# Routing arithmetic of an attention-plus-experts kernel cut into small VectorE pieces and spread over the slots of the last two batches' turns

## What was changed

Each function of the routing is divided in pieces, and `routing(b, g, slot)` calls them one by one behind the maxima of a slot. The choice of the two best experts for the first ten of twelve tiles goes to the batch before the last. `first_ranks` moves from turn 3 to turn 2 of the last batch (counted from 0), `pairs` into turn 7, where it stands before the turn's own first probability transposes. The row statistics of the batch before are divided too. The lane and block tables and the row numbers compared with them become bf16. Behind the turns, `read_pairs` comes first on VectorE, and its part that makes `choice` and `to_token` becomes `read_choices`; the last attention output goes behind the transposes of the first expert block. `slot_hi` of the first expert's second half moves from turn 6 to the tail. The late part of the routing uses the same pieces. The functions not shown (`count_order`, `order_places`, `order_list`, `early_blocks`, `early_starts`, `early_ends`, `early_places`, `rows_picked`, `rows_chosen`, `row_blocks`, `read_choices`) hold the lines of the old functions, cut apart.

```diff
+        if b == LAST and g in (2, 3, 5, 6, 7):
+            return {2: ("r", 0, 0), 3: ("v", b, 1), 5: ("t", b - 1, 0), 6: ("l", b - 1, 0), 7: ("p", 0, 0)}[g]
         if g in (1, 2):
             return "kv"[g - 1], b, 1
         if g in (3, 4, 6) and b < LAST:
             return {3: "x", 4: "k", 6: "v"}[g], b + 1, 0
         if g in (5, 7) and b > 0:
             return {5: "t", 7: "l"}[g], b - 1, 0
-        if (b, g) == (LAST, 3):
-            return "r", 0, 0
...
+            elif what == "p":
+                rt["pairs"](pe, 0)
...
         output(LAST, KV_HEADS - 2)
-        rt["pairs"](pe, 0)
         prob_transposes(LAST, KV_HEADS - 1, 3)
         values(LAST, KV_HEADS - 1)
-        output(LAST, KV_HEADS - 1)
+
+        def last_output():
+            output(LAST, KV_HEADS - 1)
+
+        return last_output
...
             exponentials(b, g, 2)
+            exponentials(b, g, 3)
+            if (b, g) == (LAST, 7):
+                rt["lane_codes_scaled"](act, 0)
+            copy_probs(b, g, 0)
             if (b, g) == (LAST, 6):
                 rt["slot_hi"](act, 0, 0)
-                rt["slot_hi"](act, 0, 1)
-            if (b, g) == (LAST, 7):
-                rt["lane_codes_scaled"](act, 0)
-            exponentials(b, g, 3)
-            copy_probs(b, g, 0)
...
         copy_probs(LAST, KV_HEADS - 1, 2)
+        rt["slot_hi"](act, 0, 1)
         copy_probs(LAST, KV_HEADS - 1, 3)
...
+            routing(b, g, 0)
...
-            if b == LAST:
-                routing(g)
...
-        def routing(g):
-
-            if g == 0:
-                rt["choose"](dve, 0, 0)
-            if g == 1:
-                rt["choose"](dve, 0, 1)
+        def routing(b, g, slot):
+
+            if b == LAST - 1:
+                routing_before(g, slot)
+            if b == LAST:
+                routing_last(g, slot)
+
+        def routing_before(g, slot):
+
+            if (g, slot) == (1, 1):
+                rt["find_best"](dve, 0, 0)
+            if (g, slot) == (1, 2):
+                rt["find_code"](dve, 0, 0)
+            if (g, slot) == (2, 2):
+                rt["mark_hot"](dve, 0, 0)
+            if (g, slot) == (4, 1):
+                rt["find_best"](dve, 0, 1)
+            if (g, slot) == (4, 2):
+                rt["find_code"](dve, 0, 1)
+            if (g, slot) == (6, 1):
+                rt["mark_hot"](dve, 0, 1)
+            if (g, slot) == (6, 2):
                 rt["both"](dve, 0)
-            if g == 4:
-                rt["order_experts"](dve)
-            if g == 5:
+
+        def routing_last(g, slot):
+
+            if (g, slot) == (0, 1):
+                rt["find_best"](dve, 1, 0)
+                rt["find_code"](dve, 1, 0)
+            if (g, slot) == (0, 2):
+                rt["mark_hot"](dve, 1, 0)
+                rt["find_best"](dve, 1, 1)
+            if (g, slot) == (0, 3):
+                rt["find_code"](dve, 1, 1)
+                rt["mark_hot"](dve, 1, 1)
+            if (g, slot) == (1, 1):
+                rt["both"](dve, 1)
+            if (g, slot) == (2, 1):
+                rt["row_stats"](dve, LAST - 1)
+            if (g, slot) == (2, 2):
+                rt["row_moments"](dve, LAST - 1)
+            if (g, slot) == (2, 3):
+                rt["row_newton"](dve, 0, 1)
+            if (g, slot) == (3, 1):
+                rt["count_order"](dve)
+            if (g, slot) == (3, 2):
+                rt["order_places"](dve)
+            if (g, slot) == (3, 3):
+                rt["order_list"](dve)
+            if (g, slot) == (4, 0):
+                rt["row_newton"](dve, 1, 2)
+            if (g, slot) == (4, 1):
+                rt["row_newton"](dve, 2, 3)
+            if (g, slot) == (4, 2):
+                rt["row_normalise"](dve, LAST - 1)
+            if (g, slot) == (4, 3):
+                rt["early_blocks"](dve)
+            if (g, slot) == (5, 0):
                 rt["early_starts"](dve)
+            if (g, slot) == (5, 1):
                 rt["choice_weights"](dve, 0)
-            if g == 6:
-                rt["early_rows"](dve)
-                rt["early_codes"](dve)
-                rt["lane_codes"](dve, 0, 0)
-            if g == 7:
-                rt["lane_codes"](dve, 0, 1)
-                rt["early_owners"](dve)
-                rt["slot_lo"](dve, 0, 0)
-                rt["slot_lo"](dve, 0, 1)
+            if (g, slot) == (5, 2):
+                rt["early_ends"](dve)
+            if (g, slot) == (5, 3):
+                rt["early_places"](dve)
+            if (g, slot) == (6, 0):
+                rt["rows_picked"](dve, 0)
+            if (g, slot) == (6, 1):
+                rt["rows_chosen"](dve, 0)
+                rt["row_lanes"](dve, 0)
+            if (g, slot) == (6, 2):
+                rt["row_blocks"](dve, 0)
+                rt["block_hots"](dve, 0, 0)
+            if (g, slot) == (6, 3):
+                rt["block_hots"](dve, 0, 1)
+                rt["group_codes"](dve, 0, 0)
+            if (g, slot) == (7, 0):
+                rt["group_codes"](dve, 0, 1)
+                rt["lane_codes"](dve, 0, 0, 0)
+            if (g, slot) == (7, 1):
+                rt["lane_codes"](dve, 0, 0, 1)
+            if (g, slot) == (7, 2):
+                rt["lane_codes"](dve, 0, 1, 0)
+            if (g, slot) == (7, 3):
+                rt["lane_codes"](dve, 0, 1, 1)
...
         batches(turn)
+        rt["read_pairs"](dve, 0)
+        inverses(LAST, KV_HEADS - 1, 3)
         out_lo(LAST, KV_HEADS - 2)
-        inverses(LAST, KV_HEADS - 1, 3)
-        rt["read_logits"](dve, LAST - 1)
-        rt["read_pairs"](dve, 0)
+        rt["read_choices"](dve, 0)
+        rt["owners_of"](dve, 0)
+        rt["slot_lo"](dve, 0, 0)
+        rt["slot_lo"](dve, 0, 1)
         out_lo(LAST, KV_HEADS - 1)
-        add_out(LAST)
+
+        def last_add():
+            add_out(LAST)
+
+        return last_add
...
-    row_block = sb("row_block", [P, 2, TILES])
-    row_lane = sb("row_lane", [P, 2, TILES])
+    row_block = sb("row_block", [P, 2, TILES], BF16)
+    row_lane = sb("row_lane", [P, 2, TILES], BF16)
+    lanes_16 = sb("lanes_16", [P, P], BF16)
+    starts_16 = sb("starts_16", [P, BLOCKS], BF16)
...
+    def choice_tiles(step):
+
+        return (slice(0, FT - TT), slice(FT - TT, FT), slice(FT, TILES))[step]
...
-        if part == 0:
-            pe.wait_ge(logits_read, LAST)
-        pe.wait_ge(lane_hot_done, (2, 4)[part])
+        pe.wait_ge(lane_hot_done, (4, 8)[part])
...
-    def choose(dve, part, c):
-
-        tiles = tiles_of(part)
+    def find_best(dve, step, c):
+
+        tiles = choice_tiles(step)
         n = range(TILES)[tiles]
         if c == 0:
             dve.wait_ge(logits_read, n[-1] // TT + 1)
...
             scores = others[:, tiles, :]
             wait_own(dve, nc.vector.scalar_tensor_tensor(out=scores, in0=hot[:, 0, tiles, :], scalar=-3e38,
                                                          in1=logits[:, tiles, :], op0=ALU.mult, op1=ALU.add))
-        same = equal[:, tiles, :]
         wait_own(dve, nc.vector.tensor_reduce(best[:, c, tiles], scores, AX.X, ALU.max))
+
+    def find_code(dve, step, c):
+
+        tiles = choice_tiles(step)
+        scores, same = (logits, others)[c][:, tiles, :], equal[:, tiles, :]
         wait_own(dve, nc.vector.tensor_tensor(same, scores, spread(best[:, c, tiles], EXPERTS), ALU.is_equal))
         wait_own(dve, nc.vector.tensor_tensor(same, same, rev[:, tiles, :], ALU.mult))
         wait_own(dve, nc.vector.tensor_reduce(code[:, tiles], same, AX.X, ALU.max))
+
+    def mark_hot(dve, step, c):
+
+        tiles = choice_tiles(step)
         wait_own(dve, nc.vector.tensor_tensor(hot[:, c, tiles, :], rev[:, tiles, :], spread(code[:, tiles], EXPERTS),
                                               ALU.is_equal))
 
...
-        rows_chosen(dve, tiles)
-        row_lanes(dve, 0)
-
-    def block_hots(dve, part):
+
+    def block_hots(dve, part, c):
 
         first, n = columns_of(part)
         count = (FT, TILES)[part]
-        for c in range(2):
-            blocks_line = starts[:, first:first + n, 0].rearrange("p (o b) -> p o b", o=1).to_broadcast([P, count, n])
-            ins = nc.vector.tensor_tensor(block_codes[:, c, 0:count, 1, 0:n], blocks_line,
-                                          spread(row_block[:, c, 0:count], n), ALU.is_equal)
-        wait_own(dve, ins)
-
-    def group_codes(dve, part):
+        blocks_line = starts_16[:, first:first + n].rearrange("p (o b) -> p o b", o=1).to_broadcast([P, count, n])
+        wait_own(dve, nc.vector.tensor_tensor(block_codes[:, c, 0:count, 1, 0:n], blocks_line,
+                                              spread(row_block[:, c, 0:count], n), ALU.is_equal))
+
+    def group_codes(dve, part, c):
 
         n = columns_of(part)[1]
         count = (FT, TILES)[part]
-        for c in range(2):
-            ins = nc.vector.tensor_tensor(block_codes[:, c, 0:count, 0, 0:n], block_codes[:, c, 0:count, 1, 0:n],
```

(77 more changed lines are left out.)

50 lines of the change are left out of this document (27 added, 23 removed).

## The computation

```python
x = x + attn(layernorm(x))      # x: 8 x 256 x 256; 32 query heads, 8 key/value heads of 64, rope, causal softmax
h = layernorm(x)
logits = einsum('bsd,de->bse', h, gate)                  # 8 experts
top_w, top_i = top_k(logits, 2); top_w = softmax(top_w)
inter = silu(h @ w0[e]) * (h @ w1[e])                    # 256 -> 512
out = x + sum over the two chosen e of top_w[e] * (inter @ wo[e])   # 512 -> 256
```

## The kernel as it stood

| | |
|---|---|
| median of the runs | 823.74 us |
| the profiled execution | 824.96 us, its span 823.0 us |
| mean granted TensorE clock | 0.976 |
| PE, PEld busy | 759.4 us (92%), 646.7 us (79%) |
| DVE, ACT, POOL busy | 509.8 us (62%), 479.9 us (58%), 420.8 us (51%) |
| chain that ended last | PE 76%, DVE 11%, ACT 5%, issue 4%, DMA 2% |
| PE busy from 440 to 500 us | 59.41 of 60 us, granted clock 1.00 |
| PE busy from 540 to 580 us | 29.75 of 40 us, granted clock 0.70 to 1.00 |
| PE busy from 580 to 600 us | 11.36 of 20 us |
| PE busy from 660 to 820 us | 150.47 of 160 us |

### One profiled run, no edit

The page is one execution under the profiler, slowest core; times in us unless marked ns, Lnnn a source line. Parts: engine busy times, 40 slices in busy tenths (PEclk is TensorE's granted clock), DMA queues, the critical chain, the costliest instruction groups (busy, mean ns, idle before and its releaser), DMA issues.

```text
span 823.0 us, 19373 instructions
## 1 busy us (share of the span) xinstructions
PE 759.4 (92%) x5952; PEld 646.7 (79%) x5952; DVE 509.8 (62%) x2098; ACT 479.9 (58%) x1537; POOL 420.8 (51%) x674
## 2 busy tenths in 40 slices
PE   3689999999999999999999999986598999999994
PEld 2578887988888888889888888875477778888883
DVE  5788677767666757757766767776545754333331
ACT  2477876776777777677677777656244442222220
POOL 0456664656565555556465665542314454555442
PEclk9899999999999999999999999988999999999998
DMA  6432122212202302131221221218832222222330
GB/s 195 141 113 94 51 74 61 65 40 66 75 31 61 78 32 65 42 72 42 64 69 41 65 72 33 53 43 295 292 115 44 45 49 46 47 41 45 53 51 6
DMA packets 52851, 61.05 MB, mean 74 GB/s; under 512 B 10544, under 2 KB 45616, under 8 KB 52752
## 3 DMA queue, kind: packets, MB, share of 16 engines
q1 hardware_dynamic: 45264, 50.46, 21.1%
q0 software_dynamic: 7488, 9.36, 6.7%
HBM read 26.21 MB, written 9.32 MB: 43 GB/s over the span
## 4 chain that ended last, share of the span: by engine, by line
PE 76%; DVE 11%; ACT 5%; issue 4%; DMA 2%; SPq 1%; POOL 0%; POOLq 0%; DVEq 0%; ACTq 0%
PE h L1505 13%; PE projected L379 10%; PE attn_out L524 10%; PE probsT L484 9%; PE scores L471 8%; PE yb L1524 8%; PE heads_out L503 5%; PE projected L400 3%; PE heads_out L506 2%; PE tg L1515 2%; PE projected L357 2%; ACT exps L596 2%; ACT exps L594 1%; DMA raw<-w_attn 1%; PE tx L1497 1%
## 5 line engine op out<-in xcount | busy, mean ns | idle before, releaser
L898 POOL TENSOR_SCALAR probs<-exps,inv_sums 128x128 f32<-128x128 f32 x256 | 97.9, 382 | 227.8 <-DVE inv_sums L729 180.9
L603 ACT COPY pT<-probsT 128x384 f32<-128x384 f32 x256 | 121.7, 476 | 85.2 <-PE probsT L484 85.1
L484 PE MATMUL probsT<-identity,probs 128*128 128x128 f32 x768 | 132.1, 282 | 13.3 <-ACT pT L603 12.4
L594 ACT ACTIVATE exps<-masked,neg_max 128x128 f32<-128x128 f32 x256 | 102.8, 402 | 61.2 <-DVE neg_max L723 61.1
L596 ACT ACTIVATE exps<-masked,neg_max 128x256 f32<-128x256 f32 x256 | 127.2, 497 | 0.0
L899 POOL TENSOR_SCALAR probs<-exps,inv_sums 128x256 f32<-128x256 f32 x256 | 123.0, 480 | 0.0
L1715 POOL DMA_INDIRECT out<-y,to_token x39 | 61.9, 1586 | 110.8 <-DVE y L1645 90.8
L379 PE MATMUL projected<-xT_hi,w 128*128 128x256 f32 x512 | 112.7, 301 | 5.9 <-DVE k_sin L711 3.6
L1505 PE MATMUL h<-experts_w,xsT_hi 128*128 x312 | 108.9, 431 | 4.7 <-issue 3.3
L484 PEld LDWEIGHTS probsT<-identity,probs 128*128 128x128 f32 x768 | 88.9, 143 | 27.5 <-POOL probs L899 15.5
L723 DVE CUSTOM_DVE_ANT_0 masked<-scores,tables 128x256 f32<-128x256 f32 x256 | 107.5, 420 | 0.2 <-issue 0.2
(11 more groups left out here) (179 smaller groups left out, 1627.5 us busy)
## 6 DMA issues: line engine op xcount, KB each, us to landing
qT<-rotated SPq DMA_DIRECT2D x256, 64.0 KB, 2.1
kT<-k_cos SPq DMA_DIRECT2D x64, 128.0 KB, 3.3
experts_w<-w_in SPq DMA_DIRECT2D x16, 512.0 KB, 5.8
raw<-w_attn SPq DMA_DIRECT2D x20, 256.0 KB, 3.2
experts_w_out<-w_out SPq DMA_DIRECT2D x8, 512.0 KB, 7.1
out<-x_all SPq DMA_DIRECT2D x8, 256.0 KB, 2.3
xn_rows<-raw SPq DMA_DIRECT2D x8, 256.0 KB, 3.3
x_all<-x SPq DMA_DIRECT2D x1, 1792.0 KB, 11.4
```

Of the source, the lines that this page charges most:

```text
L484: mm = nc.tensor.transpose(p_bank[:, at:at + P], probs[:, h, at:at + P], ident[:, :])
L594: nc.scalar.activation(exps[:, h, 0:P], masked[:, h, 0:P], ACT.Exp, bias=neg_max[:, h, 0:1], scale=-1.0, accum_out=sums[:, h, 0:1])
L603: nc.scalar.copy(pT[:, n % 2, h, :], p_bank[:, 0:3 * P]).then_inc(pT_done, 1)
L898: nc.gpsimd.tensor_scalar(probs[:, h, 0:P], exps[:, h, 0:P], inv_sums[:, h, 0:1], 1.0, ALU.mult, ALU.mult)
```

## Forecast, written ahead of the run

The prediction took the last batch as bound not by TensorE but by routing lumps delaying the next turn's maxima, then a waiting chain through the gather. Savings of 6 + 3 + 1.5, about 10.5 us, gave 813.2 us, range 807.5 to 818.5.

## Timing with the edit

New time over old: 0.984, so faster.

The changed kernel takes 810.33 us (median of four runs, 808.83 to 811.46) against 824.00 us before in the same comparison: a ratio of 0.984 with a 95% interval of 0.982 to 0.985, that is 13.7 us less. The profiled execution took 808.83 us, with a span of 807.0 us, at the quick end of the four; so the two traces lie 16.0 us apart and not 13.7.

The account below looks back on a forecast made before the run.

Parts of the forecast that it names:

- the two places named: Last batch: turns 4 to 6, to give 6 us, and the chain behind the turns up to the first expert matmul, 3 us.
- A lump at a turn's end holds up the next turn's first maxima: Last batch: routing lumped at a turn's end delays the next turn's first maxima and everything behind; turns 4 to 6 took 10.6, 10.0, 12.4 us.
- Turns 4 to 6 at about 9.0 us each, 6 us gained: Last batch: with routing pieces in the waits, these three turns take 27 us instead of 33.0, saving 6 us.
- Turns 0 to 3 about even: Last batch: these turns may give another 0.5 us, which the ten tiles chosen a batch earlier take back.
- The gather 6 us sooner, of which 3 count: Behind the last batch's turns: pairs in turn 7 start the gather some 6 us sooner against the turns; 3 us taken.
- The transposes held back by the pairs eat some of it: Last turn: its transposes now stand behind the pair matmuls, one reason only 3 of the gather's 6 us count.
- 1.5 us of clock: Last batch and first expert matmuls: less idleness should spare part of the half clock, saving 1.5 us.
- The way to the other side, 827 us: Pieces delay the batch before, pairs hold back turn 7's transposes, gather lands late among weight loads: 827 us; slower, chance 0.04.

## Review

### Why the prediction was right

The forecast was 813.2 us, with 807.5 to 818.5 us as its range; the kernel takes 810.3 us, against 824.0 before. Direction and mechanism held, and the two places named gave the gain. The main cause of the 13.7 us is that the routing no longer holds up VectorE in turns 4 to 6 of the last batch: from the first maxima of turn 4 to those of turn 7 they took 33.0 us and take 23.7. The second is the tail behind the turns, 26.0 us from turn 7's first maxima to the first expert matmul, now 20.8; and the first expert block ran 2.1 us faster at a better clock.

In part the number is luck. These three terms gave 16.7 us between the two profiled runs, where the forecast had 10.5. Two losses that its sum put at about nothing brought the total nearer to it: 0.9 to 1.9 us in the seventh batch and 0.4 to 2.0 us in turns 0 to 3.

- **A lump at a turn's end holds up the next turn's first maxima.** Right. The changed kernel with its pieces gathered again in one lump per turn took 27.4 us for the three turns, 3.7 more, and 22.3 us from turn 7 to the first expert matmul, 1.5 more: 5.2 us, and 813.8 us as the median. With the lumps in their old turns as well (order in turn 4 rather than 3, half of the lane table in 6 rather than 7) the three turns took 31.25 us, another 3.8, but the stretch behind them 19.5, 2.8 less; the median was 815.6 us, with runs from 810.1 to 818.0. So the slots give 5.2 us up to the first expert matmul, and the choice of turn 1.1, which the times do not show. Of the last 1.8 us, to the 33.0 of before, 1.1 are in turn 5. There the kernel before ran at half clock behind a wait of 3.1 us (0.50 from 550 to 555 us; the 0.70 to 1.00 given for the second half of the last batch are means over longer stretches), and the other profile kept its clock behind a wait of 2.95 us. That 1.1 us is therefore not shown to come from the placing of the pieces.
- **Turns 4 to 6 at about 9.0 us each, 6 us gained.** This is the term that was mis-sized: 7.9 us each, 9.3 us gained. The forecast took 8.6 us, worked out from 60 us in which TensorE was nearly always busy, and added to it. The same three turns of the seventh batch took 24.9 us before, 8.3 each. In turns 4 and 6 of the last batch TensorE also has no key or value projection to make: it ran 210 matmuls in the three turns where the seventh batch had 230, and was busy for 18.8 of 20 us from 540 to 560 us.
- **Turns 0 to 3 about even.** Nearly right in the profiled pair (0.4 us lost). What was not seen: row moments stand ahead of rope in turn 2, TensorE waits 1.8 us, and in six of eight profiles of kernels with these turns the granted clock fell behind it, for 1.6 us more. The profiled run of the changed kernel had neither this fall nor the longer seventh batch, which may be part of why the profiled pair lies 16.0 us apart and the medians 13.7. How much each accounts for is not shown: the six batches ahead, with nearly the same program, alone took 430.5 to 435.0 us from profile to profile.
- **The gather 6 us sooner, of which 3 count.** It is issued 11.9 us behind turn 7's first maxima rather than 17.0, 5.1 sooner, and the tail gave 5.3. With the whole old tail put back the kernel took 816.6 us, and 26.05 us from turn 7 to the first expert matmul, as before the change, so this gain does not come from the turns. Putting the pair matmuls alone back cost 3.5 us there (813.5 us); putting the last attention output back ahead of the first expert transposes cost 2.5 (813.1 us). The second was not in the sum at all: it fills the 2.6 us in which the first block is prepared.
- **The transposes held back by the pairs eat some of it.** TensorE does stand 2.0 us ahead of the pair matmuls. Yet taking 1.4 us of that wait away moved the first expert matmul by nothing (20.9 us), since the gather then took 7.5 us instead of 6.3. With five weight loads made later as well, the gather landed in 4.8 us and the first expert matmul came 18.1 us behind turn 7.
- **1.5 us of clock.** 2.1 us in the first expert block alone, and the 1.1 us of turn 5.
- **The way to the other side, 827 us.** Its parts exist and are small: the seventh batch lost 0.9 us in the profiled pair and 1.9 in most profiles, the transposes wait, the gather is slowed by the loads. None came near the gain.
- **Smaller tables.** Not in the forecast, and worth nothing measurable: with float32 tables the kernel took 810.9 us.

### What to carry to other kernels

When side work is added to a pipeline of several engines, look at what stands right behind it on its engine: 3 us behind the last inversions delay everything that the next turn's first maxima release, while the same 3 us in four pieces fall into waits. Spread it over the slots of a turn, and over turns by what each still has room for, and count what the stretch behind then pays: here the slots gave 5.2 us up to the first expert matmul, while the choice of turn gave 3.8 us within the turns and lost 2.8 behind them. Behind the last turn, order each engine's list by what starts the longest latency (here the gather), and keep one piece of independent matmul work to put under it.

A wait that the trace names is worth its length only if nothing else ends just behind it. Here 1.4 us taken off one wait went to the gather, and of 2.6 us won with a quicker gather 1.7 went to the stretch behind, where a scatter and a later gather met the moved loads.

### What the runs showed of the hardware

A small operation of VectorE can take nearly as long as a GpSimd instruction beside it. From the timelines of the changed kernel, GpSimd and then VectorE in turn 2:

```profile
522.54 1.28 POOL L967 TENSOR_TENSOR k_cos<-k_cos,k_sin 128x512 f32<-128x512 f32 x1
...
526.00 1.28 POOL L962 TENSOR_TENSOR rotated<-by_cos,by_sin 128x512 f32<-128x512 f32 x1 [0.25 <-DVE by_sin L705]
```

```profile
522.85 0.99 DVE L1262 TENSOR_SCALAR newton<-moments 128x2 f32<-128x2 f32 x1
523.88 0.17 DVE L1263 TENSOR_SCALAR newton<-newton 128x2 int32<-128x2 int32 x1
...
526.38 0.91 DVE L1269 SCALAR_TENSOR_TENSOR newton<-newton 128x2 f32<-128x2 f32 x1
```

The steps of two elements take 0.17 us (for the line of the first, L1262, that is also the median of its eight instances), but those that start under GpSimd's additions of 512 elements take 0.99 and 0.91 us and end within 0.02 us of them. The moments are so 1.7 us long ahead of rope, 0.8 of them in that one step, and TensorE waits for rope:

```profile
525.97 0.51 PE L1177 MATMUL projected<-both,squares 128*128 128x96 bf16 x12 [1.79 <-DVE by_sin L705]
```

The operation that lengthened the seventh batch is the same thing. It has 80 elements; in both profiles it starts 0.03 to 0.04 us ahead of GpSimd's addition, the first of these lines beside the 0.24 us and the second beside the 1.42 us:

```profile
454.31 1.35 POOL L967 TENSOR_TENSOR k_cos<-k_cos,k_sin 128x512 f32<-128x512 f32 x1
```

```profile
452.49 1.29 POOL L967 TENSOR_TENSOR k_cos<-k_cos,k_sin 128x512 f32<-128x512 f32 x1
```

Two of eleven profiles show the first outcome and nine the second, with nothing in the starts to tell them apart, and it decides 1.0 us of the turn.

The Trainium skill ("SBUF — State Buffer", Who interferes with whom) tells that a VectorE instruction with two SBUF inputs contends with a GpSimd instruction that reads SBUF, and that in a two-port mode whoever issues first holds the shared port pair for the whole instruction. The ends that coincide here agree with it; that the step of 0.99 us, with one input, was in such a mode is not shown by the trace.

A short gap can cost more than itself by the granted clock, and not each time: with the same 1.8 us wait, the lowest granted clock in the stretches of 5 us around it was 0.66 to 0.83 in six profiles and 1.00 in two. Behind a wait of 3.12 us it fell to 0.50 in the kernel before, and behind one of 2.95 us at the same place in another kernel it stayed at 1.00.

The landing of the first gather moved between 4.5 and 7.5 us with the weight loads in flight. The Trainium skill ("DMA: Bandwidth & Descriptors", Issuing engines are not separate DMA queues) says that transfers started by ScalarE, SyncE or GpSimd run on the same 16 engines and interleave. The two kernels with the loads moved away agree: they have 4.8 and 4.5 us, with the DMA engines busy for 0.89 and 0.72 of the stretch from 570 to 575 us where the changed kernel had 1.03.
